# Causal attention scores in 11 full tiles a group instead of 16 of shrinking width

### Which function is being tuned?

```python
# bits: bounded scores plus a bias, so no maximum is subtracted in the kernel
scores = sips_alpha[0] * jnp.tanh(raw / sips_beta[0])
scores = scores + lam * hamming[:, None, :, :] + lat
scores = jnp.where(causal[None, None], scores, -jnp.inf)
out = softmax(scores) @ v
# alibi: scores plus a slope by distance, masked the same way
att = q @ k.T / sqrt(D) + alibi_causal_mask
y = softmax(att) @ v
```

### What was edited?

For causal groups the 16 tiles become 11: the first two key blocks keep a tile for each head (512 and 384 queries), the third puts two heads of 256 queries side by side in one bank, the fourth all four heads of 128. The same matmuls are issued, several into one bank, and tanh, bias, exp each take the whole tile. The 11 tiles are spread over the group's 16 ticks; the product with the values of key block kt is placed seven ticks after the block's last tile, the last one where it stood. Counters of tiles follow the new numbering. Full groups keep 16 tiles.

```diff
+    def units(G):
+        if causal(kind_of(G)):
+            return ([(kt, [j]) for kt in range(2) for j in range(GH)] + [(2, [0, 1]), (2, [2, 3])]
+                    + [(3, [0, 1, 2, 3])])
+        return [(kt, [j]) for kt in range(TT) for j in range(GH)]
+
+    def unit_tick(G, i):
+        return 16 * G + i * 16 // len(units(G))
+
+    def queries(G, kt):
+        return T - (P * kt if causal(kind_of(G)) else 0)
...
-    pv_at = {16 * G + 4 * (kt + visit(G) - 1) + PV_LAG: (G, kt) for G in range(NG) for kt in range(0, TT, visit(G))}
+    pv_at = {}
+    for G in range(NG):
+        for kt in range(0, TT, visit(G)):
+            last = kt + visit(G) - 1
+            pv_at[unit_tick(G, last_of[G, last]) + PV_LAG - 3 if last < TT - 1 else 16 * G + 12 + PV_LAG] = (G, kt)
...
 def bias_tile(G, i):
+    kt, heads = units(G)[i]
+    n_q, q0 = queries(G, kt), P * kt
...
-    out = ring_bank(("bias", G, i))[:, 0:T - q0]
-    nc.tensor.matmul(out, hk_stack[:, n % 2, q0:q0 + P],
-                     hq_ring[:, G % HQ_RING, T * j + q0:T * j + T], start=True, stop=False)
-    nc.tensor.matmul(out[:, 0:P], w.ident_bf[:], w.mask_kq[:], start=False, stop=True
-                     ).then_inc(ring_full, 1)
+    out = ring_bank(("bias", G, i))[:, 0:n_q * len(heads)]
+    for m, j in enumerate(heads):
+        nc.tensor.matmul(out[:, n_q * m:n_q * m + n_q], hk_stack[:, n % 2, q0:q0 + P],
+                         hq_ring[:, G % HQ_RING, T * j + q0:T * j + T], start=True, stop=False)
+        last = nc.tensor.matmul(out[:, n_q * m:n_q * m + P], w.ident_bf[:], w.mask_kq[:],
+                                start=False, stop=True)
+    last.then_inc(ring_full, 1)
...
 def scores(G, i):
-    last = tile_product(out, k_ring, G, j, kt, rows, along(q_ring, G, j, rows, q0, T), not masked)
-    if masked:
-        last = nc.tensor.matmul(out[:, 0:P], w.ident_bf[:], w.mask_kq[:], start=False, stop=True)
+    for m, j in enumerate(heads):
+        last = tile_product(out[:, n_q * m:n_q * m + n_q], k_ring, G, j, kt, rows,
+                            along(q_ring, G, j, rows, T - n_q, T), not masked)
+        if masked:
+            last = nc.tensor.matmul(out[:, n_q * m:n_q * m + P], w.ident_bf[:], w.mask_kq[:],
+                                    start=False, stop=True)
     last.then_inc(st_ps, 1)
...
 def from_scores(G, i, function):
-    e = 16 * G + i
-    n = T - (P * (i // GH) if causal(kind_of(G)) else 0)
+    e, (kt, heads) = unit_no[G, i], units(G)[i]
+    n = queries(G, kt) * len(heads)
```

More of the change, by code:

```diff
@@ L322, in max_tiles @@
         return [(qt, [j], T) for j in range(GH) for qt in range(TT)]
+    def units(G):
[7 more added lines that the diff above has]
+        return T - (P * kt if causal(kind_of(G)) else 0)
+    all_units = [(G, i) for G in range(NG) for i in range(len(units(G)))]
+    unit_no = {unit: e for e, unit in enumerate(all_units)}
+    unit_at = {unit_tick(*unit): unit for unit in all_units}
+    tanh_no, exp_no = {}, {}
+    for t in range(16 * NG + EXP_LAG):
+        unit = unit_at.get(t - EXP_LAG)
+        if unit and not has_max(unit[0]):
+            exp_no[unit] = len(exp_no) + 1
+        unit = unit_at.get(t)
+        if unit and has_max(unit[0]):
+            exp_no[unit] = len(exp_no) + 1
+        elif unit:
+            tanh_no[unit] = len(tanh_no) + 1
+    last_of = {(G, kt): max(i for i, unit in enumerate(units(G)) if unit[0] == kt)
+               for G in range(NG) for kt in range(TT)}
+    exps_until, most = {}, 0
+    for G in range(NG):
+        for kt in range(TT):
+            most = max(most, *(exp_no[G, i] for i in range(last_of[G, kt] + 1)))
+            exps_until[G, kt] = most
     ring_at = {}
@@ L336, in layers @@
         else:
-            for i in range(16):
-                ring_at.setdefault(16 * G + LAG + i + BIAS_AT, []).append(("bias", G, i))
+            for i in range(len(units(G))):
+                ring_at.setdefault(unit_tick(G, i) + LAG + BIAS_AT, []).append(("bias", G, i))
     max_no = {G: n for n, G in enumerate(G for G in range(NG) if has_max(G))}
@@ L803, in load_stacks @@
                     if G >= RING:
-                        sp.wait_ge(st_ps, 16 * (G - RING) + 16)
+                        sp.wait_ge(st_ps, unit_no[G - RING + 1, 0])
                     done, cols = stack_in[G % RING], slice(GH * T * g, GH * T * g + GH * T)
@@ L837, in load_bias @@
                             before = NGRP * bits_runs[n - 2] + NGRP - 1
-                            sp.wait_ge(ring_full, full_of["bias", before, 15])
+                            sp.wait_ge(ring_full, full_of["bias", before, len(units(before)) - 1])
                         sp.dma_start(hk_stack[:, n % 2, :],
@@ L842, in load_bias @@
                     if bits_no[G] >= HQ_RING:
-                        sp.wait_ge(ring_full, full_of["bias", bits_groups[bits_no[G] - HQ_RING], 15])
+                        before = bits_groups[bits_no[G] - HQ_RING]
+                        sp.wait_ge(ring_full, full_of["bias", before, len(units(before)) - 1])
                     src = d.u_scratch[n][:, :, GH * g:GH * g + GH, :].rearrange("i c h t -> c i (h t)")
@@ L1131, in bias_tile @@
                 def bias_tile(G, i):
-                    kt, j, q0 = i // GH, i % GH, P * (i // GH)
+                    kt, heads = units(G)[i]
+                    n_q, q0 = queries(G, kt), P * kt
                     if i == 0:
@@ L1139, in bias_tile @@
                     n = no.bits[runs[groups[G][0]][1]]
-                    out = ring_bank(("bias", G, i))[:, 0:T - q0]
-                    nc.tensor.matmul(out, hk_stack[:, n % 2, q0:q0 + P],
-                                     hq_ring[:, G % HQ_RING, T * j + q0:T * j + T], start=True, stop=False)
-                    nc.tensor.matmul(out[:, 0:P], w.ident_bf[:], w.mask_kq[:], start=False, stop=True
-                                     ).then_inc(ring_full, 1)
+                    out = ring_bank(("bias", G, i))[:, 0:n_q * len(heads)]
[5 more added lines that the diff above has]
+                    last.then_inc(ring_full, 1)
                 def scores(G, i):
                     kind = kind_of(G)
-                    kt, j, e = i // GH, i % GH, 16 * G + i
-                    q0 = P * kt if causal(kind) else 0
+                    (kt, heads), e = units(G)[i], unit_no[G, i]
+                    n_q = queries(G, kt)
                     if G == 0 and i == 0:
@@ L1161, in scores @@
                     if e >= SB:
-                        before = (e - SB) // 16
-                        if has_max(before):
-                            pe.wait_ge(exp_done, e - SB + 1)
+                        before = all_units[e - SB]
+                        if has_max(before[0]):
+                            pe.wait_ge(exp_done, exp_no[before])
                         else:
-                            pe.wait_ge(tanh_done, 16 * bits_no[before] + (e - SB) % 16 + 1)
+                            pe.wait_ge(tanh_done, tanh_no[before])
                     rows = ALL_ROWS if has_max(G) else SCORE_ROWS
-                    out = ps_st[:, e % SB, 0:T - q0]
+                    out = ps_st[:, e % SB, 0:n_q * len(heads)]
                     masked = kind == "alibi"
-                    last = tile_product(out, k_ring, G, j, kt, rows, along(q_ring, G, j, rows, q0, T), not masked)
-                    if masked:
-                        last = nc.tensor.matmul(out[:, 0:P], w.ident_bf[:], w.mask_kq[:], start=False, stop=True)
+                    for m, j in enumerate(heads):
[4 more added lines that the diff above has]
+                                                    start=False, stop=True)
                     last.then_inc(st_ps, 1)
@@ L1177, in times_v @@
                     kind, s, a = runs[r]
-                    pe.wait_ge(exp_done, 16 * G + GH * (kt + visit(G)))
+                    pe.wait_ge(exp_done, exps_until[G, kt + visit(G) - 1])
                     if kt == 0:
@@ L1184, in times_v @@
                     for k in range(kt, kt + visit(G)):
-                        q0 = P * k if causal(kind) else 0
+                        n_q = queries(G, k)
                         for j in range(GH):
-                            last = nc.tensor.matmul(ps_o[32 * j:32 * j + HD + 1, q0:T],
+                            i = next(i for i, (k_, heads) in enumerate(units(G)) if k_ == k and j in heads)
+                            at = n_q * units(G)[i][1].index(j)
+                            last = nc.tensor.matmul(ps_o[32 * j:32 * j + HD + 1, T - n_q:T],
                                                     vx[:, r % V_RING, k, GH * g + j, :],
-                                                    probs[(16 * G + GH * k + j) % P_RING][:, 0:T - q0],
+                                                    probs[unit_no[G, i] % P_RING][:, at:at + n_q],
                                                     start=(k == 0), stop=(k == TT - 1))
@@ L1204, in _ @@
                             bias_tile(G, k)
-                    if 0 <= t < 16 * NG:
```

(34 more changed lines are left out.)

### Where does the old version spend its time?

The page is one execution under the profiler, slowest core; times in us unless marked ns, Lnnn a source line. Parts: engine busy times, 40 slices in busy tenths (PEclk is TensorE's granted clock), DMA queues, the critical chain, the costliest instruction groups (busy, mean ns, idle before and its releaser), DMA issues.

```text
span 2105.7 us, 44682 instructions
## 1 busy us (share of the span) xinstructions
PE 1794.8 (85%) x15933; PEld 790.3 (38%) x15933; DVE 1641.3 (78%) x3955; ACT 1268.4 (60%) x2893; POOL 587.7 (28%) x709
## 2 busy tenths in 40 slices
PE   3998988898898888887888898998889889889885
PEld 1332324443332332332234443333334545555542
DVE  7998857888888888887747889888787757776763
ACT  0566668997665555554568998665555435554450
POOL 2332333332221112233343332222212322222203
PEclk7999999999999999999999999999999989998995
DMA  4212133442122112212123332122122212221100
GB/s 132 65 59 63 52 93 105 105 116 70 51 58 64 56 61 64 67 38 58 54 84 105 106 102 69 52 67 66 58 71 75 71 48 88 84 87 60 60 24 18
DMA packets 127807, 148.79 MB, mean 71 GB/s; under 512 B 43212, under 2 KB 104320, under 8 KB 127584
## 3 DMA queue, kind: packets, MB, share of 16 engines
q1 hardware_dynamic: 124798, 143.79, 23.1%
q0 software_dynamic: 768, 1.31, 0.4%
q10 hardware_dynamic: 2020, 0.83, 0.2%
HBM read 101.65 MB, written 43.71 MB: 69 GB/s over the span
## 4 chain that ended last, share of the span: by engine, by line
PE 44%; DVE 30%; ACT 9%; issue 8%; POOL 5%; DMA 3%; ACTq 0%; SPq 0%; POOLq 0%; DVEq 0%
DVE n_neg_max L1976 14%; PE n_ps_o L1187 12%; PE n_ps_st L672 5%; PE n_ps_max L672 5%; PE n_ps_max L927 4%; ACT w_probs L1342 3%; PE n_ps_max L669 2%; ACT w_probs L1357 2%; DVE n_stats L1574 2%; PE n_ps_st L669 2%; DVE n_o_t L2011 2%; PE n_ps_max L1141 1%; PE n_ps_max L981 1%; PE n_ps_max L917 1%; DVE w_probs L1999 1%
## 5 line engine op out<-in xcount | busy, mean ns | idle before, releaser
L1342 ACT ACTIVATE w_probs<-n_ps_st 128x512 f32<-128x512 f32 (+3 forms) x2048 | 1005.3, 525 | 707.4 <-PE n_ps_st L672 268.2
L1976 DVE TENSOR_REDUCE n_neg_max<-n_ps_max 128x1 f32<-128x512 f32 x1376 | 881.6, 665 | 256.8 <-PE n_ps_max L1117 97.2
L672 PE MATMUL n_ps_st<-w_q_ring,w_k_ring 98*128 98x512 bf16 (+7 forms) x1536 | 497.9, 333 | 15.2 <-ACT w_probs L1342 13.9
L1187 PE MATMUL n_ps_o<-w_probs,w_vx 128*9 128x512 f32 (+3 forms) x4096 | 437.6, 535 | 2.0 <-DVE n_o_t L2011 1.1
L672 PE MATMUL n_ps_max<-w_k_ring,w_q_ring 96*128 96x512 bf16 (+3 forms) x1024 | 345.0, 354 | 45.7 <-DVE n_neg_max L1976 24.1
L1999 DVE SCALAR_TENSOR_TENSOR w_probs<-w_probs,w_alpha,n_ps_max 128x256 f32<-128x256 f32 (+3 forms) x512 | 265.0, 536 | 76.6 <-ACT w_probs L1342 41.5
L1357 ACT ACTIVATE w_probs<-w_probs 128x256 f32<-128x256 f32 (+3 forms) x512 | 254.7, 500 | 3.3 <-DVE w_probs L1999 3.0
L1399 POOL TENSOR_TENSOR n_ve<-n_mv,w_eps 128x4 f32<-128x4 f32 x80 | 16.0, 200 | 800.3 <-DVE n_mv L1579 658.3
L669 PE MATMUL n_ps_max<-w_k_ring,w_q_ring 96*32 96x512 bf16 x2048 | 212.5, 394 | 26.3 <-DVE n_neg_max L1976 13.5
L669 PE MATMUL n_ps_st<-w_q_ring,w_k_ring 98*32 98x512 bf16 x2048 | 210.5, 393 | 0.2
L672 PEld LDWEIGHTS n_ps_st<-w_q_ring,w_k_ring 98*128 98x128 bf16 (+1 forms) x1536 | 152.0, 99 | 153.5 <-ACT w_probs L1342 62.3
(11 more groups left out here) (289 smaller groups left out, 2130.7 us busy)
## 6 DMA issues: line engine op xcount, KB each, us to landing
w_q_ring<-q_scratch SPq DMA_DIRECT2D x384, 96.0 KB
w_k_ring<-k_scratch SPq DMA_DIRECT2D x96, 288.0 KB
n_hq_ring<-u_scratch SPq DMA_DIRECT2D x96, 156.0 KB
k_scratch<-n_k_parts SPq DMA_DIRECT2D x32, 384.0 KB, 3.5
q_scratch<-n_q_parts SPq DMA_DIRECT2D x32, 384.0 KB, 3.2
w_k_ring<-k_scratch SPq DMA_DIRECT2D x96, 96.0 KB
u_scratch<-n_k_parts SPq DMA_DIRECT2D x8, 288.0 KB
u_scratch<-n_k_parts SPq DMA_DIRECT2D x24, 96.0 KB
```

Of the source, the lines that this page charges most:

```text
L672: return nc.tensor.matmul(out, stack[:, j, P * t:P * t + P], moving, start=True, stop=stop)
L1187: last = nc.tensor.matmul(ps_o[32 * j:32 * j + HD + 1, q0:T], vx[:, r % V_RING, k, GH * g + j, :], probs[(16 * G + GH * k + j) % P_RING][: ...
L1342: return nc.scalar.activation(probs[e % P_RING][:, 0:n], ps_st[:, e % SB, 0:n], function)
L1976: v.tensor_reduce(neg_max[:, n % 2, qt, heads[0]:heads[-1] + 1], ps_max[:, r % RB, 0:keys * len(heads)].rearrange("p (j k) -> p j k", k=keys),
```

### What were the times without the change?

| | |
|---|---|
| time, median of 3 (lowest to highest) | 2120.04 us (2119.28 to 2121.15) |
| profiled execution, its own time | 2107.51 us |
| span of the profiled execution | 2105.7 us |
| granted TensorE clock, mean | 0.946 |
| TensorE busy | 1794.8 us, 85% |
| VectorE busy | 1641.3 us, 78% |
| ScalarE busy | 1268.4 us, 60% |
| GpSimd busy | 587.7 us, 28% |
| chain that ended last | PE 44%, DVE 30%, ACT 9%, issue 8% |

### What happened to the run time?

Change in run time: -0.64%.

| | before | after |
|---|---|---|
| median (lowest to highest), 11 runs each | 2116.60 us (2109.99 to 2125.67) | 2103.04 us (2093.61 to 2115.78) |
| ratio, 95% interval | | 0.9936 (0.9914 to 0.9958) |
| span of the profiled execution | 2105.7 us | 2108.1 us |
| granted TensorE clock in it | 0.946 | 0.935 |

The kernel is faster by 13.6 us. The two profiled executions show the opposite order, since that of before was among the quickest of its kernel and that of after among the slower ones. So the two spans say nothing of the change, and the traces are compared stretch by stretch.

What follows compares the result with a forecast made beforehand. Bits was taken as a loop of three nearly full engines, alibi as led by TensorE with ScalarE waiting. Gains of 16 us in bits and 4 us in alibi sum to 20 us: 2100 us, within 2072 to 2128 us.

Steps and rivals of the forecast that it cites:

- half of an overstated saving of VectorE: Bits groups: of 33 us saved by VectorE's bias step over 32 groups, half is on the path, 16 us.
- 16 of 20 us in the bits groups: Bits groups: fewer fixed costs on a path shared with a nearly full TensorE gain 16 us.
- the ring's waits: Bits groups: five bank claims a group leave the shared ring; these waits and VectorE hold only part of the path.
- 33 us in all: VectorE's bias step in bits groups: merged tiles save 1.02 us a group, 33 us over 32 groups.
- Alibi: 4 us forecast: Alibi stretch: only ScalarE saves work; TensorE's weight loads waited 12.1 us for it, so 4 us gained.
- The way to the slower end: 64 causal groups: late handover and value products stall TensorE 0.7 us each, 45 us, giving 2145 us; slower 0.16.
- The even spread over the ticks: Causal groups: equal tiles spread evenly over the ticks could add to the gain; no size given.

### Why was the prediction right in direction and off in its steps?

**The main cause.** The kernel became faster mainly because ScalarE issues 10 instructions fewer in each of the 32 bits groups (5 tanh, 5 exp). With only these put back, head by head on the packed tiles, and all else of the change kept, it took 2123.46 us against 2102.65 us for the change measured again and 2115.59 us for the kernel before. Tiles, bank handovers and VectorE's instructions were the change's in that run, so none of these alone is the gain.

**Direction and time: held, the size in part by luck.** The forecast was 2100 us and faster; measured were 2103.04 us and a ratio of 0.9936 (0.9914 to 0.9958). The size was 20 us forecast and 13.6 us measured (2116.60 to 2103.04). The bulk of the forecast was half of an overstated saving of VectorE, while the saving that paid, ScalarE's, had no number; that the two came near each other was luck. The base helped too: the forecast was counted from 2120.04 us, a median of three.

**Where the gain lies: bits, held.** The prediction put 16 of 20 us in the bits groups. With 11 tiles in bits alone the kernel took 2100.33 us beside 2115.46 us, all of the gain.

**Which engine's saving counts: wrong.** The prediction saw that ScalarE saves on tanh and exp in the bits groups but gave it no term; it took VectorE's bias step and the ring's waits as what held the path, and TensorE's largest wait there was for a bank that this step releases (27.3 us in 240). That wait did shrink, to 13.4 us. But with VectorE's step alone put back to one instruction a head the kernel took 2108.30 us, ratio 0.9958 (0.9939 to 0.9977): some 5 us of the gain were VectorE's by the medians, and the intervals allow none. The row named who released the bank last; VectorE itself had been waiting there, 10.6 us for ScalarE's tanh and 10.5 us for the bias matmul, and each tile passes through ScalarE twice. That ScalarE's saving pays is shown by putting it back; why it pays more than VectorE's is only argued from these waits. A wait has to be followed back through the engine that it names.

**What an instruction saves: overstated.** The prediction priced VectorE's vanished instructions by differences of mean lengths, 33 us in all. VectorE's busy time fell by 17.8 us, and rose by 15.5 us when the 160 instructions were put back: 0.10 us each (15.5 / 160). Instructions that follow each other overlap, so a length holds time that the next one does not wait for. For ScalarE it is the same: four exps of 128 columns back to back took 0.91 us and one of 512 took 0.64 us, so each further instruction cost 0.09 us, though one of 128 has a mean length of 0.335 us. Ten instructions in 32 groups cost 24.3 us of busy time, not the 70 us that lengths alone suggested.

The Trainium skill's page "Perfetto Trace Analysis", section "Optimizing Scalar/DVE Operations", states an overhead for each instruction of about 93 ns for ScalarE on SBUF and 51 ns on PSUM, and that the latency seen in a profile is about twice this, as half overlaps with the next instruction. This trace agrees for an exp from SBUF, 90 ns ((0.91 - 0.64) / 3); a tanh from PSUM cost 67 ns ((0.80 - 0.60) / 3), a third more than stated. Mean lengths in the kernel before would make it 227 ns for an exp and 199 ns for a tanh (four of 128 columns less one of 512, by 3), 2.5 and 3 times what was measured. An estimate by that page, 160 times 93 and 160 times 51 ns, is 23 us; measured were 24.3 us.

**Alibi: 4 us forecast, none shown.** With 11 tiles in alibi alone the ratio was 0.9991 (0.9973 to 1.0008), an interval that would also hold 4 us; but with 11 tiles in bits alone nothing of the gain was missing. ScalarE saved 13.7 us of busy time in alibi and waits for TensorE's masked scores as long as before, 195 of 440 us. The forecast rested on TensorE's weight loads waiting 12.1 us there for ScalarE to free a score bank. With 11 tiles in alibi alone that wait fell to 3.1 us, but the idle time before the same loads that ended in no wait the profile shows rose from 5.0 to 9.8 us. The prediction's own reasoning, that ScalarE is the one who waits, held, and pointed to less than 4 us.

**The way to the slower end: the waits came, 45 us didn't.** The prediction named the late handover of wide tiles and the later value products, three ticks later (in bits groups it is one to three), at 45 us. The waits are in the change's own trace: in 210 us of the second bits stretch VectorE waits 15.9 us for tanh (9.3 before) and the loads for the value products 8.2 us for exp (3.0 before), while the wait for a bank of the shared ring fell from 32.2 to 15.5 us. With ScalarE's instructions put back they are 23.6 and 10.5 us, likely in part because VectorE then waits for up to four tanhs on one tile, and the kernel is 8 us slower than before (2123.46 against 2115.59), though VectorE keeps its saving. Whether the waits cost those 8 us is open: that kernel's executions had a mean granted clock of 0.935 (0.940 for the kernel before beside them), and at the same clock, as the next paragraph shows, the two take the same time. The even spread over the ticks, which the prediction thought might add, wasn't isolated; 16 narrow tiles put on the change's ticks took 2153.75 us, and TensorE's weight loads then waited 25.5 us for one of the three score banks where it was 8.8 us.

**A term that was missing: the clock.** The change's executions had a lower granted TensorE clock: its mean was 0.941 over 23 executions of the kernel before and 0.938 over 17 after. A line fitted through each kernel's executions gives 2115.4 and 2100.3 us at 0.940, 15.1 us apart, with 1.4 to 1.6 us for each 0.001 of clock. At 0.937, a clock that every one of these sets holds, such lines give 2104.4 us for the change, 2108.0 us with VectorE's instructions put back, 2121.1 us with ScalarE's put back and 2121.4 us for the kernel before measured beside these two. So at the same clock ScalarE's instructions are worth the whole gain, and VectorE's some 4 us. In one stretch the clock is plain: the first sixteen bits groups took 214.0 us at 0.99 in a run with 11 tiles in bits alone, and with the same instructions 221.0 us at 0.95 in the full change. Whether the change lowers the clock, or the clock only happened to be lower, was not settled.

### What carries over to other kernels?

When tiles are merged, count what it saves as the instructions that disappear times the extra time of one that runs back to back (here 0.07 to 0.10 us on VectorE and ScalarE), not as a difference of mean lengths. When a bank's releaser ends the longest wait, ask what the releaser had been waiting for. In a loop over three engines, put back one engine's share at a time to see whose saving is paid. Merging for an engine that already waits bought nothing clear of the noise here (ratio 0.9991, alibi alone), and wide tiles lengthened the waits at the handover even though they won (VectorE's for tanh from 9.3 to 15.9 us).

### What did the runs show of the hardware?

The time of one kernel goes closely with TensorE's mean granted clock from one execution to the next: 2093.61 us at 0.942 and 2115.78 us at 0.930 for the changed kernel, a spread of 22 us where the effect studied is 13.6 us. A single pair of profiles had the wrong sign.

The clock fell in the same stretch in both traces of the change (0.95 and 0.94 in the first bits stretch) and not in the run with the same instructions there (0.99). What decides it was not found.
